# One change to a two-layer transformer kernel: how the last group's expert rows reach the output

## The chip, the cores and the metric

The kernel runs on one core of one Trainium2 chip. The time is device microseconds of one execution. Three runs of the kernel before took 1670.82, 1664.18 and 1670.51 us; their median is 1670.51 us.

## What is computed

Two transformer layers over 32 batches of 164 tokens (36 image patches and 128 text rows) of width 192. The change touches only the last step, a mixture of experts:

```
h = h + moe(layernorm(h))
moe: 5248 tokens in 8 groups of 656 tokens; per group 8 experts, top 2 of each token, capacity 205
  logits = x @ w_router; probs = softmax(logits); gate, idx = top_k(probs, 2)
  each token goes to a slot of each of its two experts (dropped if the expert is full)
  h_e = relu(expert_in @ wi[e]); expert_out = h_e @ wo[e]
  out[token] = sum over its two slots of gate * expert_out[slot]
```

## The kernel before, in words

First a block runs attention, dense layers and second attention over the batches (until about 1084 us). The residual `h` stays in SBUF as 82 partitions x 64 tiles x 192. Then the block with the experts runs over groups g = 0 to 7 (`group_loop`; groups 1 to 5 are a hardware loop, 0, 6 and 7 are written out). Each engine has its own order:

- DVE: `group_stats` and `group_apply` (L501) write the normalized rows of group g+2 to `xg`; `combine(g-1)` (L1510, L1516) adds gate times the gathered rows to `h`, in two halves.
- POOL: `scatter(g+1)`: 16 indirect DMAs (L528) of 82 rows each write `xg` to `slots_in`, a DRAM table with 208 slots per expert and group; then `gather(g-1)`: once all eight experts' outputs of group g-1 have landed in `slots_out`, a copy of the indices (L1399) and 16 indirect DMAs (L1405) fetch rows into `yg`.
- SP: for each expert `load(g, e)` (L1359) brings its 208 rows to `xin` (104 partitions x 2 rows), once the scatter of the group has landed; then `store(g-1)` (L1370) writes `out_g` to `out`.
- PE, for each expert: turn (L1436, needs `xin`), `up` (L1446), `down` (L1466). The turn runs two experts ahead of `down`, so the turn of group 7's expert 0 stands before the `up` of group 6's expert 7.
- ACT, for each expert: copies of turn and up results (L1542, L1548), then `down` (L1558): the copy of the expert's 208 output rows from PSUM to `y[e % 2]` and its store to `slots_out` (L1561).

After group 7, `gather(7)`, `combine(7)` and `store(7)` follow by themselves.

Of the kernel before, what the change touches and what calls it, by code (L numbers as in the profile page):

```python
# [24 lines left out]
HT = T // 2  # L25
# [25 lines left out]
TEXT_ROWS = ((0, NPATCH, NPATCH + 32), (0, NPATCH + 32, HT), (1, 0, 80), (1, 80, HT))  # L51
CONSTS = 16 * len(TEXT_ROWS) + 16
# [12 lines left out]
C_ALL = C_HALF + 8  # L65
# [23 lines left out]
def program(nc, patchesT, txt, tok_w, tok_bias, tok_b, wq, wk, wv, wo, anchor_w, anchors, lam,  # L89
# [14 lines left out]
    slots_in = nc.dram_tensor("slots_in", [ALL_SLOTS, D], F32, kind="Internal").ap()  # L104
# [50 lines left out]
    zeros_src = cut(128, D)  # L155
# [44 lines left out]
    xin = [cut(CT, 2, D) for _ in range(2)]  # L200
# [6 lines left out]
    xg = cut(HT, GT, D)  # L207
# [21 lines left out]
    from_slot = sb("from_slot", [HT, G, TOPK * GT], U32)  # L229
    to_slot_g = sb("to_slot_g", [HT, TOPK * GT], U32)  # L230
# [34 lines left out]
    full = {n: sem(f"{n}_in_psum") for n, _, _ in USES}  # L265
    taken = {n: sem(f"{n}_taken") for n, _, _ in USES}
# [4 lines left out]
    text_in = sem("text_in")  # L271
# [3 lines left out]
    act_setup = sem("act_setup")  # L275
    tok_full = sem("tok_full")
    tok_taken = sem("tok_taken")
    h_emb = [sem("h_first_emb"), sem("h_emb")]
# [11 lines left out]
    p1_made = [sem(f"p1_{u}_made") for u in range(6)]  # L290
# [16 lines left out]
    to_copied = sem("scatter_indices_copied")  # L307
# [6 lines left out]
    out_stored = sem("out_stored")  # L314
    xin_in = [sem(f"xin{n}_in") for n in range(2)]
# [179 lines left out]
    def group_apply(dve, g):  # L495


        wait(dve, scattered, 256 * g)
        dve.wait_ge(xg_rstd, g + 1)
        for t in range(GT):  # L500
            op = nc.vector.tensor_scalar(xg[:, t, :], at(h, 8 * g + t).rearrange("p a d -> p (a d)"),  # L501
                                         g_mv[:, t, 0:1], g_rstd[:, t:t + 1], ALU.subtract, ALU.mult)
        op.then_inc(xg_made, 1)
# [51 lines left out]
    with nc.Block() as blk:  # L555

        @blk.sync
        def _(sp):
# [43 lines left out]
            for b0 in range(8, B, 8):  # L602
                load_text(b0, text_in)
# [3 lines left out]
            sp.wait_ge(pool_setup, 1)  # L607
            sp.dma_start(slots_in.rearrange("(p a) d -> p a d", p=128),
                         zeros_src.unsqueeze(1).to_broadcast([128, ALL_SLOTS // 128, D])).then_inc(zeros_out, 16)
            sp.dma_start(slots_out.rearrange("(p a) d -> p a d", p=128),  # L610
                         zeros_src.unsqueeze(1).to_broadcast([128, ALL_SLOTS // 128, D])).then_inc(zeros_out, 16)
# [6 lines left out]
        def _(pool):  # L618
            P = nc.gpsimd
            P.memset(zeros_src, 0.0).then_inc(pool_setup, 1)  # L620
# [16 lines left out]
            def over_sum1(u, at):  # L637
                wait(pool, inv1_made[u // 2], at(-1))
                rows, inv = p1_rows(u)
                P.tensor_tensor(rows, rows, inv, ALU.mult).then_inc(p1_made[u], 1)  # L640
# [43 lines left out]
        def _(pe):  # L684
# [52 lines left out]
            pe.wait_ge(act_setup, 1)  # L737
# [8 lines left out]
            for m in range(2):  # L746
                q_op = rest(bank[0], wq_s, 0, x1T, 0, 2, m)
                k_op = rest(bank[1], wk_s, 0, x1T, 1, 2, m)
            q_op.then_inc(full["q0"], 1)
# [5 lines left out]
            def body(i):  # L755
# [62 lines left out]
                def probs1(u):  # L818
                    b = free(f"probs1T_{u}")
                    wait(pe, p1_made[u], at(-2))  # L820
                    if u in (2, 4):
                        wait(pe, p1_made[u + 1], at(-2))
# [67 lines left out]
                if runs(i, 2):  # L890
                    wait(pe, taken["x3T"], at(-1))
                    q_bank, k_bank = free("q1"), free("k1")
                    whole(q_bank, w_attn_s, 0, x3T, 0, 2)
                    whole(k_bank, w_attn_s, D, x3T, 1, 2)
                    for m in range(2):
                        q_op = rest(q_bank, w_attn_s, 0, x3T, 0, 2, m)
                        k_op = rest(k_bank, w_attn_s, D, x3T, 1, 2, m)
                    q_op.then_inc(full["q1"], 1)
                    k_op.then_inc(full["k1"], 1)
# [72 lines left out]
                if runs(i, -1):  # L972
                    k_bank = free("k0")
                    whole(k_bank, wk_s, 0, x1T, 1, 2)
                    for m in range(2):
                        q_op = rest(q_bank, wq_s, 0, x1T, 0, 2, m)
                        k_op = rest(k_bank, wk_s, 0, x1T, 1, 2, m)
                    q_op.then_inc(full["q0"], 1)
                    k_op.then_inc(full["k0"], 1)
# [25 lines left out]
        def _(dve):  # L1005
# [14 lines left out]
            dve.wait_ge(consts_in, CONSTS)  # L1020
            V.tensor_copy(mask_bf[:, :], con[0:HT, C_MASK:C_MASK + 4 * HT]).then_inc(vec_setup, 1)
# [64 lines left out]
            def over_sum1(u, at):  # L1086
                wait(dve, inv1_made[u // 2], at(-1))
                rows, inv = p1_rows(u)
                V.tensor_tensor(rows, rows, inv, ALU.mult).then_inc(p1_made[u], 1)
# [35 lines left out]
            def body(i):  # L1125
# [9 lines left out]
                if isinstance(i, int) and i == 3:  # L1135

                    dve.wait_ge(h_emb[1], 96)
                    dve.wait_ge(text_in, 48 * len(TEXT_ROWS))
# [9 lines left out]
                if runs(i, 2):  # L1148
                    need(dve, "q1", at)
                    for odd in range(2):  # L1150
                        op = V.scalar_tensor_tensor(
# [4 lines left out]
                    op.then_inc(taken["q1"], 1)  # L1156
# [98 lines left out]
        def _(act):  # L1255
            A = nc.scalar.activation
            act.wait_ge(consts_in, CONSTS)
            A(ident_bf[:, :], ident[0:HT, 0:HT], ACT.Copy).then_inc(act_setup, 1)
# [90 lines left out]
    with nc.Block() as blk:  # L1349
        @blk.sync  # L1350
        def _(sp):
# [33 lines left out]
            store(G - 1)  # L1385
            sp.wait_ge(out_stored, 64 * G)

        @blk.gpsimd
        def _(pool):
            P = nc.gpsimd  # L1390

            def gather(g):
# [8 lines left out]
                for half in range(2):  # L1401
                    for k in range(TOPK):
                        for t in range(HALF_GT * half, HALF_GT * (half + 1)):
# [4 lines left out]
                                bounds_check=ALL_SLOTS - 1, oob_is_err=False).then_inc(gathered[half], 16)  # L1408

# [4 lines left out]
            def body(g, ahead, behind):  # L1414
# [75 lines left out]
        def _(dve):  # L1490
# [41 lines left out]
            combine(G - 1)  # L1532

        @blk.scalar
        def _(act):
# [43 lines left out]
            for n in range(2):  # L1579
                act.wait_ge(y_out[n], 64 * G)  # L1580
# [13 lines left out]
def constants():  # L1594
# [14 lines left out]
    c[:, C_HALF:C_HALF + 8] = -0.5  # L1609
    return c  # L1610
# [64 lines left out]
```

## Time and profile before

| | us |
|---|---|
| profiled execution, its own time | 1668.73 |
| span of its trace | 1666.7 |
| median of the three runs | 1670.51 |
| PE busy | 1544.1 (93%) |
| DVE, ACT, POOL busy | 872.6, 869.8, 772.6 |

The page's 40 slices are 41.7 us each. Digits are tenths of a slice: PE stands at 9 through nearly all of them and at 0 in the last, in which only POOL (5), DVE (1) and the DMA engines work, and the granted clock of PE is 0.5. In the timeline a row merges neighbours of one line, and a queue's row (SPq, ACTq) counts the issue of transfers, not their landing. "L" numbers are lines of the kernel.

### The profile page before, as it was taken

What the parts mean: (1) busy time and instruction counts of PE and PEld (TensorE: products, weight loads), DVE (VectorE), ACT (ScalarE), POOL (GpSimd) and SP (SyncE); (2) the same over time, 40 slices, a digit from 0 to 9 for tenths busy, and PEclk for the clock granted to TensorE, in tenths of its full rate; (3) what the DMA queues carried; (4) which work ended last, traced back from release to release, by engine and by line L of the source; (5) the groups of instructions that cost most, each with busy time, mean ns of one, the idle gap of its engine ahead of it and who ended that gap; (6) DMA issues with size and microseconds to landing.
All of it is one profiled execution on the core that took longest, in us unless ns stands there. A gap on an engine that the chain in (4) does not pass through costs nothing. (4 is left out here: it accounts for less than half of the span.)

```text
span 1666.7 us, 39919 instructions
## 1 busy us (share of the span) xinstructions
PE 1544.1 (93%) x14640; PEld 1349.3 (81%) x14640; DVE 872.6 (52%) x2553; ACT 869.8 (52%) x3300; POOL 772.6 (46%) x690
## 2 busy tenths in 40 slices
PE   6799999999999999999999997688979999999990
PEld 6678888888888888888888885577969999999990
DVE  2477777777877777778777776461021121110011
ACT  1367677677777776777767763322322332333220
POOL 0134343434443434344434341507786787786235
PEclk9789999999999999999999996689989999999995
DMA  9980000000000000000000001182232333333221
GB/s 251 283 257 2 1 0 0 0 0 0 0 0 0 0 0 0 0 0 0 0 0 0 1 2 37 24 264 64 70 80 70 80 94 71 79 94 74 57 61 41
DMA packets 101304, 85.67 MB, mean 51 GB/s; under 512 B 33032, under 2 KB 94981, under 8 KB 101252
## 3 DMA queue, kind: packets, MB, share of 16 engines
q1 hardware_dynamic: 60996, 58.11, 12.2%
q0 software_dynamic: 32768, 16.63, 4.9%
q10 hardware_dynamic: 7488, 10.23, 1.9%
q8 instruction: 34, 0.56, 0.1%
q14 instruction: 18, 0.15, 0.0%
HBM read 40.80 MB, written 42.76 MB: 50 GB/s over the span
## 5 line engine op out<-in xcount | busy, mean ns | idle before, releaser
L1288 ACT ACTIVATE arena<-bank,arena 82x82 f32<-82x82 f32 (+1 forms) x768 | 263.6, 358 | 117.6 <-DVE arena L1069 117.6
L640 POOL TENSOR_TENSOR arena<-arena 82x492 f32<-82x492 f32 x180 | 178.6, 1005 | 241.7 <-DVE arena L1079 241.7
L1466 PE MATMUL bank<-arena 128*104 128x192 f32 x1536 | 265.2, 329 | 0.0
L1466 PEld LDWEIGHTS bank<-arena 128*104 128x104 f32 x1536 | 245.3, 170 | 15.8 <-issue 15.8
L1262 ACT ACTIVATE arena<-bank 82x492 f32<-82x492 f32 (+1 forms) x318 | 151.0, 525 | 178.3 <-PE bank L829 107.7
L1446 PE MATMUL bank<-arena 128*128 128x208 f32 (+1 forms) x1536 | 234.6, 353 | 0.0
L1446 PEld LDWEIGHTS bank<-arena 128*128 128x128 f32 (+1 forms) x1536 | 203.1, 193 | 16.8 <-issue 16.4
L1405 POOL DMA_INDIRECT arena<-slots_out,from_slot_g x128 | 187.8, 1467 | 46.2 <-issue 44.3
L627 POOL TENSOR_TENSOR arena<-arena,con 82x2 f32<-82x2 f32 x128 | 89.1, 696 | 256.9 <-DVE arena L1035 256.9
L528 POOL DMA_INDIRECT slots_in<-arena,to_slot_g x128 | 180.7, 1412 | 49.2 <-issue 47.2
L1510 DVE SCALAR_TENSOR_TENSOR arena<-arena,h 82x192 f32<-82x192 f32 x64 | 22.5, 411 | 310.2 <-DMA arena<-slots_out,from_slot_g 310.2
L635 POOL TENSOR_TENSOR arena<-arena 82x492 f32<-82x492 f32 x64 | 93.0, 1470 | 155.7 <-DVE arena L1074 155.7
L1548 ACT ACTIVATE arena<-bank 128x416 f32<-128x416 f32 (+1 forms) x256 | 89.5, 437 | 127.5 <-PE bank L1446 127.5
L1288 ACT ACTIVATION_READ_ACCUMULATOR arena<-bank,arena 82x1 f32 x768 | 155.7, 203 | 0.0
L710 PE MATMUL bank<-arena 128*96 128x164 f32 (+1 forms) x896 | 154.1, 314 | 0.0
L1278 ACT ACTIVATE arena<-bank,arena 82x164 f32<-82x164 f32 x384 | 144.7, 392 | 8.9 <-DVE arena L1056 8.9
L1069 DVE TENSOR_REDUCE arena<-bank 82x2 f32<-82x328 f32 (+1 forms) x288 | 125.1, 487 | 44.7 <-PE bank L792 41.0
L952 PE MATMUL bank<-arena 128*82 128x192 f32 x768 | 131.2, 328 | 2.8 <-ACT arena L1321 2.7
L1558 ACT ACTIVATE arena<-bank 104x384 f32<-104x384 f32 x64 | 31.4, 490 | 196.3 <-PE bank L1466 196.3
L710 PEld LDWEIGHTS bank<-arena 128*96 128x96 f32 (+1 forms) x896 | 131.3, 182 | 0.8 <-issue 0.2
L952 PEld LDWEIGHTS bank<-arena 128*82 128x82 f32 x768 | 114.1, 152 | 19.6 <-issue 9.8
L829 PE MATMUL bank<-con,arena 82*82 82x82 f32 x1152 | 106.6, 244 | 9.1 <-DVE arena L1093 8.8
(120 smaller groups left out, 2541.9 us busy)
## 6 DMA issues: line engine op xcount, KB each, us to landing
slots_in<-arena SPq DMA_DIRECT2D x1, 9984.0 KB, 33.5
slots_out<-arena SPq DMA_DIRECT2D x1, 9984.0 KB, 64.6
arena<-slots_in SPq DMA_DIRECT2D x64, 156.0 KB
slots_out<-arena ACTq DMA_DIRECT2D x64, 156.0 KB
arena<-in_wi SPq DMA_DIRECT2D x16, 384.0 KB, 5.9
arena<-in_wo_moe SPq DMA_DIRECT2D x8, 576.0 KB, 7.6
out<-arena SPq DMA_DIRECT2D x16, 240.0 KB
arena<-in_patchesT SPq DMA_DIRECT2D x2, 1296.0 KB, 11.2
```

The costliest lines, as they stand in the source:

```text
L528: nc.gpsimd.indirect_dma_start(out=slots_in, out_offset=bass.IndirectOffsetOnAxis(ap=to_slot_g[:, n:n + 1], axis=0), in_=xg[:, n % GT, :], ...
L640: P.tensor_tensor(rows, rows, inv, ALU.mult).then_inc(p1_made[u], 1)
L710: mm(b[0:wide, m * T:(m + 1) * T], w[:, 1 - half, col + m * wide:col + (m + 1) * wide], xT[:, 1 - half, :], start=(m == 0), stop=False)
L829: op = tr(b[0:HT, j * HT:(j + 1) * HT], src, ident[0:HT, 0:HT])
L952: op = mm(b[0:HT, t * D:(t + 1) * D], hid[:, m, t * HT:(t + 1) * HT], ffn_out_s[:, m, :], start=(m == 0), stop=(m == FM - 1))
L1069: V.tensor_reduce(o, s, AX.X, ALU.max, negate=True).then_inc(nmax1_made[g], 1)
L1262: A(dst, src, ACT.Copy).then_inc(taken[name], 1)
L1278: op = A(p0[:, t, hd, :], bank[r][0:HT, m * T:(m + 1) * T], ACT.Exp, bias=nmax0[:, t, hd:hd + 1], accum_out=sum0[:, t, hd:hd + 1])
L1288: op = A(dst[:, hd, :], bank[r][0:HT, n * w:(n + 1) * w], ACT.Exp, bias=nmax1[:, t, hd:hd + 1], accum_out=sum1[:, t, hd:hd + 1])
L1405: P.indirect_dma_start(out=yg[:, n, :], out_offset=None, in_=slots_out, in_offset=bass.IndirectOffsetOnAxis(ap=from_slot_g[:, n:n + 1], ax ...
L1446: return mm(hid_banks[b][:, k * SLOTS:(k + 1) * SLOTS], wi_s[e][rows, c, m * 128:(m + 1) * 128], xinT[e % 2][rows, c, :], start=start, sto ...
L1466: op = mm(y_banks[e % 2][0:CT, t * D:(t + 1) * D], hidT[e % 2][:, m, t * CT:(t + 1) * CT], wo_moe_s[e][:, m, :], start=(m == 0), stop=(m = ...
```

## The change

- Rows of `slots_in` grow from 192 to 194 numbers (`DW`): the token's row in the output if its group were the last, and its gate. Empty slots hold 1e6 in both. `group_apply` writes both; in group 7 POOL rewrites the gate between the scatters of first and second choices.
- At the start of group 7, ahead of its loads, SP writes the group's `h` to `out` and reads the two extra numbers of all its slots into `slot_meta` (four transfers). POOL turns them into integers, `slot_rows`.
- In group 7 ACT scales the rows of each expert by the gate while it copies them, and doesn't store them. POOL adds them to `out`: two indirect DMAs per expert with an add at the destination (`add_rows`), each expert's after those of the one before have landed. The adds of experts 0 to 3 stand among the 16 gathers of group 6, after each four; 4 to 7 follow.
- `gather(7)`, `combine(7)` and `store(7)` are gone. Semaphores were freed: `q0` and `k0`, `q1` and `k1` share one each for "in PSUM" (and `q1`, `k1` one for "taken"), `p1_made` drops two of six, and the copy to `ident_bf` moves from ACT to DVE.

The diff, its core:

```diff
+DW = D + 2
-    slots_in = nc.dram_tensor("slots_in", [ALL_SLOTS, D], F32, kind="Internal").ap()
+    slots_in = nc.dram_tensor("slots_in", [ALL_SLOTS, DW], F32, kind="Internal").ap()
...
-    full = {n: sem(f"{n}_in_psum") for n, _, _ in USES}
-    taken = {n: sem(f"{n}_taken") for n, _, _ in USES}
+    full = {n: sem(f"{n}_in_psum") for n, _, _ in USES if n not in ("q0", "q1")}
+    taken = {n: sem(f"{n}_taken") for n, _, _ in USES if n != "q1"}
+    for late, early in (("k0", "q0"), ("k1", "q1")):
+        full[early] = full[late]
+    taken["q1"] = taken["k1"]
...
         dve.wait_ge(xg_rstd, g + 1)
+        if isinstance(g, int) and g == 0:
+            nc.vector.tensor_copy(xg[:, :, D], con[0:HT, C_ROW:C_ROW + GT])
+        nc.vector.tensor_copy(xg[:, :, D + 1], gate[:, g, 0, :] if isinstance(g, int) else
+                              gate[:, bass.ds(g, 1), 0, :].rearrange("p a t -> p (a t)"))
...
         for n in range(first, last):
+            if isinstance(g, int) and g == G - 1 and n == GT:
+                pool.wait_ge(scattered, 256 * g + 128)
+                nc.gpsimd.tensor_copy(xg[:, :, D + 1], gate[:, g, 1, :]).then_inc(to_copied, 1)
+                pool.wait_ge(to_copied, G + 1)
...
             def body(g, ahead, behind):
                 sp.wait_ge(scattered, 256 * g + 256)
+                if not ahead:
+                    kept = slice(GT * g, GT * g + GT)
+                    for p0, p1 in ((0, STORE), (STORE, HT)):
+                        sp.dma_start(out_rows[g][p0:p1, :, :], h[p0:p1, kept, :]).then_inc(kept_and_meta, 16)
+                    for t in range(2):
+                        sp.dma_start(slot_meta[:, t, :, :],
+                                     slots_in.rearrange("(n p t) d -> t p n d", t=2, p=CT)[t, :, E * g:E * g + E, D:DW]
+                                     ).then_inc(kept_and_meta, 16)
...
             group_loop(sp, body)
-            store(G - 1)
-            sp.wait_ge(out_stored, 64 * G)
+            sp.wait_ge(out_stored, 64 * (G - 1))
...
+                        if between:
+                            add_rows(between[2 * half + k])
+
+            def add_rows(e):
+                pool.wait_ge(y_taken, E * (G - 1) + 2 * e + 2)
+                if e:
+                    pool.wait_ge(y_added[1 - e % 2], 32 * ((e + 1) // 2))
+                for t in range(2):
+                    P.indirect_dma_start(
+                        out=out.rearrange("b t d -> (b t) d"),
+                        out_offset=bass.IndirectOffsetOnAxis(ap=slot_rows[:, E * t + e:E * t + e + 1], axis=0),
+                        in_=y[e % 2][:, t, :], in_offset=None, bounds_check=B * T - 1, oob_is_err=False,
+                        compute_op=ALU.add).then_inc(y_added[e % 2], 16)
...
+                if not ahead:
+                    pool.wait_ge(kept_and_meta, 64)
+                    P.tensor_copy(slot_rows[:, :].rearrange("p (t e) -> p t e", e=E), slot_meta[:, :, :, 0]).then_inc(to_copied, 1)
+                    pool.wait_ge(to_copied, G + 2)
                 if behind:
-                    gather(g - 1)
+                    gather(g - 1, range(4) if not ahead else ())
 
             group_loop(pool, body)
-            gather(G - 1)
+            for e in range(4, E):
+                add_rows(e)
+            for n in range(2):
+                pool.wait_ge(y_added[n], 32 * (E // 2))
...
-                wait(pe, y_taken, n - 1)
+                wait(pe, y_taken, n - 1 + (e - 1 if isinstance(g, int) and g == G - 1 and e > 1 else 0))
...
             group_loop(dve, body)
-            combine(G - 1)
...
+                if isinstance(g, int) and g == G - 1:
+                    wait(act, y_out[e % 2], 64 * g)
+                    wait(act, y_added[e % 2], 32 * (e // 2))
+                    act.wait_ge(kept_and_meta, 64)
+                    for t in range(2):
+                        A(y[e % 2][:, t, :], y_banks[e % 2][0:CT, t * D:(t + 1) * D], ACT.Copy,
+                          scale=slot_meta[:, t, e, 1:2]).then_inc(y_taken, 1)
+                    return
                 wait(act, y_out[e % 2], 64 * g + 16 * (e // 2))
```

## Rows read from the trace of the kernel before

**Rows 1.** Timeline, the end: start us, length us, engine, line, operation, count [idle before]

```profile
1617.52 8.05 PE L1466 MATMUL bank<-arena 128*104 128x192 f32 x48
...
1625.60 0.49 ACT L1558 ACTIVATE arena<-bank 104x384 f32<-104x384 f32 x1 [3.41 <-PE bank L1466]
...
1628.27 0.19 POOL L1399 COPY from_slot_g<-from_slot 82x16 uint32<-82x16 uint32 x1 [28.11 <-DMA slots_out<-arena]
1629.40 1.49 POOL L1405 DMA_INDIRECT arena<-slots_out,from_slot_g  x1 [0.94 <-POOL from_slot_g L1399]
1631.19 1.46 POOL L1405 DMA_INDIRECT arena<-slots_out,from_slot_g  x1 [0.30 <-issue]
...
1655.91 1.46 POOL L1405 DMA_INDIRECT arena<-slots_out,from_slot_g  x1 [0.30 <-issue]
1660.95 1.40 DVE L1510 SCALAR_TENSOR_TENSOR arena<-arena,h 82x192 f32<-82x192 f32 x4 [11.31 <-DMA arena<-slots_out,from_slot_g]
1662.39 1.40 DVE L1516 SCALAR_TENSOR_TENSOR arena<-arena 82x192 f32<-82x192 f32 x4
```

**Rows 2.** Windows: us, busy (count) of each engine, clock, DMA share, GB/s

```profile
1659.00:1660.00 1.00, 0.00 (x0) 0.00 (x0) 0.00 (x0) 0.00 (x0) 0.00 (x0) 0.50 0.11 42
```

**Rows 3.** Timeline, POOL and ACT at the start of the last group

```profile
1570.93 0.19 POOL L1399 COPY from_slot_g<-from_slot 82x16 uint32<-82x16 uint32 x1 [33.22 <-DMA slots_out<-arena]
...
1572.07 1.48 POOL L1405 DMA_INDIRECT arena<-slots_out,from_slot_g  x1 [0.95 <-POOL from_slot_g L1399]
...
1575.13 0.49 ACT L1558 ACTIVATE arena<-bank 104x384 f32<-104x384 f32 x1 [3.04 <-PE bank L1466]
...
1614.26 0.49 ACT L1558 ACTIVATE arena<-bank 104x384 f32<-104x384 f32 x1 [3.04 <-PE bank L1466]
...
1621.70 0.49 ACT L1558 ACTIVATE arena<-bank 104x384 f32<-104x384 f32 x1 [3.04 <-PE bank L1466]
```

**Rows 4.** Timeline, POOL's last scatter to slots_in of group 7 and the next copy

```profile
1502.57 1.40 POOL L528 DMA_INDIRECT slots_in<-arena,to_slot_g  x1 [0.30 <-issue]
1508.25 0.19 POOL L1399 COPY from_slot_g<-from_slot 82x16 uint32<-82x16 uint32 x1 [4.28 <-issue]
```

**Rows 5.** Timeline, last scatter of group 1 and what its landing released

```profile
1150.77 1.40 POOL L528 DMA_INDIRECT slots_in<-arena,to_slot_g  x1 [0.30 <-issue]
...
1155.01 2.40 DVE L501 TENSOR_SCALAR arena<-h,arena 82x192 f32<-82x192 f32 x8 [28.20 <-DMA slots_in<-arena,to_slot_g]
```

**Rows 6.** DMA queues of stretches 1626:1629, 1629:1645 and 1663.5:1667: packets, MB, share

```profile
q10 hardware_dynamic: 117, 0.16, 19.4%
...
DMA packets 1008, 0.47 MB, mean 30 GB/s; under 512 B 907, under 2 KB 907, under 8 KB 1008
...
q0 software_dynamic: 1008, 0.47, 15.2%
...
q1 hardware_dynamic: 346, 0.25, 27.5%
```

**Rows 7.** Timeline: SP's loads for group 7, and the turn that needs the first

```profile
1544.92 46.52 SPq L1359 DMA_DIRECT2D arena<-slots_in  x8
...
1551.46 0.52 PE L1436 MATMUL bank<-con,arena 104*128 104x104 f32 x4
```

**Rows 8.** Timeline: SP's first load of all, and PE after it

```profile
1084.84 0.76 SPq L1359 DMA_DIRECT2D arena<-slots_in  x2
...
1087.32 0.95 PE L1436 MATMUL bank<-con,arena 104*128 104x104 f32 x4 [2.98 <-DMA arena<-slots_in]
```

**Rows 9.** Timeline: a load behind a store, and PE after it

```profile
1418.79 0.94 SPq L1370 DMA_DIRECT2D out<-arena  x2
...
1420.34 6.95 SPq L1359 DMA_DIRECT2D arena<-slots_in  x3
...
1426.22 0.57 PE L1436 MATMUL bank<-con,arena 104*128 104x104 f32 x4 [0.82 <-DMA arena<-slots_in]
```

**Rows 10.** Timeline: the longest stall of PE in the groups

```profile
1234.36 0.95 PE L1436 MATMUL bank<-con,arena 104*128 104x104 f32 x4 [11.83 <-DMA arena<-slots_in]
```

More of the change, by code:

```diff
@@ L64 @@
 C_HALF = C_BASE + 128
-C_ALL = C_HALF + 8
+C_ROW = C_HALF + 8
+C_ALL = C_ROW + 8
 USES = ([("scores0_0", 0, 0), ("probs1T_0", 3, 3), ("probs1T_1", 3, 4), ("q1", 2, 5), ("k1", 2, 6), ("probs1T_2", 3, 3), ("probs1T_3", 3, 4)]
@@ L154, in program @@
     tok_b_s = cut(PB, D)
-    zeros_src = cut(128, D)
+    zeros_src = cut(128, DW)
     x1 = cut(HT, 2, D)
@@ L199, in program @@
     assert 2 * F + FM * D <= layer0_end
-    xin = [cut(CT, 2, D) for _ in range(2)]
+    xin = [cut(CT, 2, DW) for _ in range(2)]
     xinT = [cut(128, 2, SLOTS) for _ in range(2)]
@@ L206, in program @@
     assert cur[0] >= batch_end
-    xg = cut(HT, GT, D)
+    xg = cut(HT, GT, DW)
+    slot_meta = cut(CT, 2, E, 2)
     yg = cut(HT, TOPK * GT, D)
@@ L229, in program @@
     from_slot = sb("from_slot", [HT, G, TOPK * GT], U32)
+    slot_rows = sb("slot_rows", [CT, E * 2], U32)
     to_slot_g = sb("to_slot_g", [HT, TOPK * GT], U32)
@@ L289, in program @@
     p0_made = [sem(f"p0_{u}_made") for u in range(4)]
-    p1_made = [sem(f"p1_{u}_made") for u in range(6)]
+    p1_made = {u: sem(f"p1_{u}_made") for u in (0, 1, 3, 5)}
     proj_bias_added = sem("proj_bias_added")
@@ L306, in program @@
     xg_made = sem("xg_made")
-    to_copied = sem("scatter_indices_copied")
+    to_copied = sem("scatter_inputs_copied")
     from_copied = sem("gather_indices_copied")
@@ L314, in program @@
     out_stored = sem("out_stored")
+    kept_and_meta = sem("last_group_rows_stored_and_slot_meta_in")
+    y_added = [sem(f"y{n}_added") for n in range(2)]
     xin_in = [sem(f"xin{n}_in") for n in range(2)]
@@ L619, in _ @@
             P = nc.gpsimd
-            P.memset(zeros_src, 0.0).then_inc(pool_setup, 1)
+            P.memset(zeros_src[:, 0:D], 0.0).then_inc(pool_setup, 1)
+            P.memset(zeros_src[:, D:DW], BIG).then_inc(pool_setup, 1)
             P.memset(v1, 0.0).then_inc(pool_setup, 1)
@@ L639, in over_sum1 @@
                 rows, inv = p1_rows(u)
-                P.tensor_tensor(rows, rows, inv, ALU.mult).then_inc(p1_made[u], 1)
+                op = P.tensor_tensor(rows, rows, inv, ALU.mult)
+                if u in p1_made:
+                    op.then_inc(p1_made[u], 1)
             def body(i):
@@ L736, in _ @@
             pe.wait_ge(vec_setup, 2)
-            pe.wait_ge(act_setup, 1)
             pe.wait_ge(x_made[0], 1)
@@ L746, in _ @@
             for m in range(2):
-                q_op = rest(bank[0], wq_s, 0, x1T, 0, 2, m)
+                rest(bank[0], wq_s, 0, x1T, 0, 2, m)
                 k_op = rest(bank[1], wk_s, 0, x1T, 1, 2, m)
-            q_op.then_inc(full["q0"], 1)
             k_op.then_inc(full["k0"], 1)
@@ L819, in probs1 @@
                     b = free(f"probs1T_{u}")
-                    wait(pe, p1_made[u], at(-2))
-                    if u in (2, 4):
-                        wait(pe, p1_made[u + 1], at(-2))
+                    wait(pe, p1_made[u if u < 2 else u | 1], at(-2))
                     for j in range(6):
@@ L895, in body @@
                     for m in range(2):
-                        q_op = rest(q_bank, w_attn_s, 0, x3T, 0, 2, m)
+                        rest(q_bank, w_attn_s, 0, x3T, 0, 2, m)
                         k_op = rest(k_bank, w_attn_s, D, x3T, 1, 2, m)
-                    q_op.then_inc(full["q1"], 1)
                     k_op.then_inc(full["k1"], 1)
@@ L975, in body @@
                     for m in range(2):
-                        q_op = rest(q_bank, wq_s, 0, x1T, 0, 2, m)
+                        rest(q_bank, wq_s, 0, x1T, 0, 2, m)
                         k_op = rest(k_bank, wk_s, 0, x1T, 1, 2, m)
-                    q_op.then_inc(full["q0"], 1)
                     k_op.then_inc(full["k0"], 1)
@@ L1020, in _ @@
             dve.wait_ge(consts_in, CONSTS)
+            V.tensor_copy(ident_bf[:, :], ident[0:HT, 0:HT])
             V.tensor_copy(mask_bf[:, :], con[0:HT, C_MASK:C_MASK + 4 * HT]).then_inc(vec_setup, 1)
@@ L1088, in over_sum1 @@
                 rows, inv = p1_rows(u)
-                V.tensor_tensor(rows, rows, inv, ALU.mult).then_inc(p1_made[u], 1)
+                op = V.tensor_tensor(rows, rows, inv, ALU.mult)
+                if u in p1_made:
+                    op.then_inc(p1_made[u], 1)
             def take_probs(name, dst, src, at):
@@ L1135, in body @@
                 if isinstance(i, int) and i == 3:
-                    dve.wait_ge(h_emb[1], 96)
-                    dve.wait_ge(text_in, 48 * len(TEXT_ROWS))
+                    dve.wait_ge(h_emb[1], 96 + 48 * len(TEXT_ROWS))
                 if runs(i, 0):
@@ L1150, in body @@
                     for odd in range(2):
-                        op = V.scalar_tensor_tensor(
+                        V.scalar_tensor_tensor(
                             out=q1p[:, odd, :, :],
@@ L1257, in _ @@
             act.wait_ge(consts_in, CONSTS)
-            A(ident_bf[:, :], ident[0:HT, 0:HT], ACT.Copy).then_inc(act_setup, 1)
             def take(name, dst, src, at):
@@ L1390, in _, with gather @@
             P = nc.gpsimd
-            def gather(g):
+            def gather(g, between=()):
                 for n in range(2):
@@ L1579, in _ @@
             for n in range(2):
-                act.wait_ge(y_out[n], 64 * G)
+                act.wait_ge(y_out[n], 64 * (G - 1))
 R_START = 13
@@ L1609, in constants @@
     c[:, C_HALF:C_HALF + 8] = -0.5
+    c[:, C_ROW:C_ROW + GT] = (GT * (G - 1) + np.arange(GT))[None, :] * HT + p[:, None]
     return c
```

15 lines of the change are left out of this document (6 added, 9 removed).

## The prediction, made before the result

> **What bounds the kernel now.** I read the page first: PE is busy 93% of the span, and only the last slice has it at 0. So a change of the tail pays in full, and a change on another engine pays only where PE waits. Then the timeline from the last matmul on [rows 1]. PE ends at 1617.52 + 8.05 = 1625.57, ACT's last copy at 1626.09. The stored rows land by 1628.27, when POOL copies the indices. The first gather starts at 1629.40; 16 gathers of 1.46 us, 0.30 apart, end at 1657.37. DVE starts 3.58 us later, at 1660.95, works to 1663.79, and the store ends the span at 1666.7. That is 41.1 us behind PE, and 28.0 of them are POOL's 16 issues. This is what the change attacks.
>
> **The new end, step by step.** Everything behind PE's end goes: gathers, sums, store. In its place stands a chain on POOL. It starts before PE's end, so I count it from the first gather of group 6, at 1572.07 [rows 3].
>
> (1) 16 gathers at a pitch of 1.46 + 0.30 = 1.76 [rows 1]: 28.2 us.
>
> (2) Among them the adds of experts 0 to 3, 8 DMAs. Call the issue of one I. No accumulating DMA is in the trace. The nearest rows are the scatter, 1.40 [rows 4], and the gather, 1.46 [rows 1], both of 82 rows, where an add has 104. Lower end 1.40. Upper end: time in proportion to rows and to three addresses per row (destination read, source read, write) in place of two: 1.40 x 104/82 x 1.5 = 2.7. I take 1.6, near the measured rows: gather and scatter differ by 0.06 though they swap ends, and I expect most of the 1.4 to be fixed. 8 x (1.6 + 0.3) = 15.2 us.
>
> (3) After a wait POOL needs 0.95 us to its next DMA in place of 0.30 (the copy and the first gather, [rows 3]); four times 0.65 = 2.6. It could be 0 where the wait was met long before.
>
> So the last issue of expert 3 ends at 1572.07 + 28.2 + 15.2 + 2.6 - 0.3 = 1617.8.
>
> (4) Call the time from the end of the issue to the landing L. A gather of 82 rows has 3.58 [rows 1], a scatter 1155.01 - 1152.17 = 2.84 [rows 5]. Both carry a part that an add of 104 rows should not have: the gather's 63 KB run at 42 GB/s near its end, with 0.11 of the 16 DMA engines busy, which is two engines [rows 2], 1.5 us. 104 partitions spread wider: a 104-partition store leaves 117 packets, 104 + 13, so 13 engines [rows 6]. A spread scatter would then have about 2.84 - 1.5 + 0.3 = 1.6; for reading the destination and for the add I put 1.0 on top: L = 2.7. Lower end 1.7, upper end 5.0 (on two engines, with the destination read as well: 3.58 + 1.5).
>
> The Trainium skill, page "DMA: Bandwidth & Descriptors", section "Anatomy of one DMA — SWDGE (gpsimd) path", fits a DMA issued by GpSimd with a fixed 2.0 us plus bytes / 436 GB/s; 80 KB would give 2.2 us, and with that as L the end would come 5 x 0.5 = 2.5 us earlier. The traced gather, 3.58, is slower than that fit.
>
> (5) Experts 4 to 7 are serial: POOL waits for the landing before. A period is 0.95 + I + 0.30 + I + L = 7.15, and the last four end at 1617.8 + 2.7 + 4 x 7.15 = 1649.1. PE isn't what they wait for: y of expert 7 would be ready at 1626.1 [rows 1] and is wanted at 1642.
>
> (6) ACT now waits in `down` for the adds of the expert two before, and behind it stand the relus of the next expert. In this schedule y of expert 5 waits for expert 3's adds until 1620.5 (it ran at 1614.26, [rows 3]). The relus of expert 7 stand behind it and delay the last matmuls by about 1 us, but those have 15 us of slack against (5). The saved stores of ACT are hidden anyway.
>
> (7) SP's four new transfers stand ahead of group 7's first load. That load is issued at 1544.92, its turn on PE runs at 1551.46 [rows 7]: 6.5 us. An unhindered load took 2.48 us [rows 8], of which I count 2.0 latency and 0.5 transfer; one 1.5 us behind a store took 5.9 and made PE wait 0.82 [rows 9]. New in front: 504 KB of `h`, at the rate of the last store (27.5% of 16 engines x 3.5 us for 0.25 MB, so 0.96 us; [rows 6]) 2.0 us; and 1664 pieces of 8 bytes, 128 on each of 13 engines. Small packets on POOL's queue cost at most 15.2% x 16 us x 16 / 1008 = 39 ns in the mean, and about 11 ns if the large ones among them go at the store's rate [rows 6]. I take 40, as each is a read of its own: 5.1 us. Landing: 1544.92 + 2.0 + 2.0 + 5.1 + 0.5 = 1554.5, so PE stalls for 3.1 us (0 with 11 ns, 5.7 with 60), and the gathers of group 6 start that much later. POOL's wait for these transfers is over by then.
>
> The Trainium skill, "DMA: Bandwidth & Descriptors", section "Specifications", says that below 512 bytes the DMA engine does a read-modify-write. This speaks against these loads: doubling a mean of 24 ns to 48 would give a stall of 4.2 us in place of 3.1.
>
> (8) Small things: `group_apply` gets a copy of about 0.17 us. It is on the path only in groups 1 to 3, where the chain through POOL makes PE wait 11.83 us [rows 10]: 0.5. In group 7 POOL's new wait for 8 scatters (2.84 + 0.2 + dispatch, some 4 us) falls into its idle 4.28 us before 1508.25 [rows 4]: 0, and up to 1.5 us if that cover is short, but those gathers aren't late for anything. Wider rows add 1% to transfers that are hidden: 0. The shared semaphores let DVE and ACT read q one matmul (about 0.1 us) later; PE asks for both q and k before it goes on: 0. The final notice: 0.2.
>
> **Sum.** End = 1613.8 + 16 I + 5 L, where 1613.8 = 1572.07 + 28.2 + 2.4 + 2.6 - 0.3 + 4 x 1.25 + 3.8 (the 3.8 being 3.1 + 0.5 + 0.2). With I = 1.6 and L = 2.7: 1652.9, 13.8 less than 1666.7. The profiled execution's own time is 1668.73, so 1654.9; the median of the runs is 1.8 above it, so 1656.7. I say 1656.0.
>
> **Rivals.**
> (A) Adds as cheap as a spread scatter: I = 1.4, L = 1.7, no stall of PE: 1613.8 - 3.1 + 22.4 + 8.5 = 1641.6, a time of 1644. For it: gather and scatter hardly differ in issue. Against it: the destination must be read.
> (B) The adds land late: L = 4.5 to 5.0 at I = 1.6 to 2.0, as they run on two engines like the 82-row DMAs. 1613.8 + 16 x 1.8 + 5 x 4.8 = 1666.6, a time of 1669, no change. For it: two engines in [rows 2]. Against: the 13 in [rows 6].
> (C) Slower: POOL's issue grows with rows and with a second read address, I = 2.7 at all 16 adds. With L = 3.0: 1613.8 + 43.2 + 15 = 1672.0, a time of 1675; with L = 5, 1685. It decides from I = 2.46 on (at L = 2.7, where 16 I + 5 L = 52.9). For it: the trace has no row that bounds I from above. Against: busy POOL time per DMA looks fixed.
> (D) The 8-byte loads take far longer, a stall of 10 us: 1652.9 + 7 = 1660, a time of 1663.
>
> **How the numbers follow.** Forecast 0.45 (1647 to 1662, I 1.4 to 1.8, L 2.2 to 3.6); A 0.12; B 0.14; C 0.22; D 0.07. About 0.5%, or 8.4 us, is what a measurement here can tell from no change: 1662.1 and 1678.9 are the bounds. Faster: forecast, A and 0.03 of D, 0.60. Same: B, the rest of D and 0.02 of C, 0.20. Slower: the rest of C, 0.20. The range reaches from A's side, 1643, over B and D into C, 1680, and leaves out some 0.2.
>
> **What would show it.** In the trace after: the start-to-start time of the adds (I + 0.30, so 1.9 in a pair); the period of the last four pairs (7.15); the idle time of PE's turn near 1551 (3.1); the end of expert 3's adds near 1621; POOL idle, not issuing, for about half of the last 29 us. A period above 11 would make the prediction wrong, as would adds that wait for PE.

## The result and the profile after

The changed kernel took 1650.3 us in the median (4 runs, 1645.35 to 1651.08) against 1668.53 for the one before (4 runs), a ratio of 0.9888 with a 95% interval of 0.9857 to 0.9918. In a second series beside other kernels the ratio was 0.991 (0.9881 to 0.9939), 1652.57 against 1668.65. So the medians differ by 18.2 and 16.1 us, and the intervals reach from 13.7 to 23.9 us in the first series and from 10.2 to 19.9 in the second. The forecast was 1656.0 in a range of 1643 to 1680, with 13.8 us less of span than in the profiled execution before.

The page of the changed kernel; the last slice now has PE at 4, since a slice is 41.1 us and PE works into it:

```profile
span 1643.6 us, 39931 instructions
...
PE 1540.4 (94%) x14640; PEld 1344.9 (82%) x14640; DVE 868.8 (53%) x2546; ACT 870.8 (53%) x3307; POOL 775.2 (47%) x692
...
PE   6799999999999999999999997769879999999994
...
POOL 0234344343434434444343432606687777876365
```

The profiled execution took 1645.35 us and is the fastest of its series: 23.1 us less of span than before. The tail accounts for 19.8 of them. The timeline of the changed kernel from the first gather of group 6 (L1425) through the adds (L1438), with ACT's scaling of expert 5's rows (L1602), answers to [rows 1, 3]:

```profile
1568.94 1.48 POOL L1425 DMA_INDIRECT arena<-slots_out,from_slot_g  x1 [0.95 <-POOL from_slot_g L1419]
...
1574.25 1.46 POOL L1425 DMA_INDIRECT arena<-slots_out,from_slot_g  x1 [0.31 <-issue]
...
1576.01 1.67 POOL L1438 DMA_INDIRECT out<-arena,slot_rows  x1 [0.30 <-issue]
...
1579.93 1.50 POOL L1425 DMA_INDIRECT arena<-slots_out,from_slot_g  x1 [0.30 <-issue]
...
1611.25 1.62 POOL L1438 DMA_INDIRECT out<-arena,slot_rows  x1 [0.30 <-issue]
...
1614.22 8.05 PE L1507 MATMUL bank<-arena 128*104 128x192 f32 x48
1614.97 0.73 ACT L1602 ACTIVATE arena<-bank,arena 104x192 f32<-104x192 f32 x2 [7.05 <-DMA out<-arena,slot_rows]
...
1615.71 1.60 POOL L1438 DMA_INDIRECT out<-arena,slot_rows  x1 [2.84 <-ACT arena L1602]
...
1622.14 1.61 POOL L1438 DMA_INDIRECT out<-arena,slot_rows  x1 [2.91 <-ACT arena L1602]
...
1628.47 1.60 POOL L1438 DMA_INDIRECT out<-arena,slot_rows  x1 [2.81 <-ACT arena L1602]
...
1634.87 1.60 POOL L1438 DMA_INDIRECT out<-arena,slot_rows  x1 [2.88 <-DMA out<-arena,slot_rows]
1636.78 1.60 POOL L1438 DMA_INDIRECT out<-arena,slot_rows  x1 [0.30 <-issue]
```

PE ends at 1614.22 + 8.05 = 1622.27 and the span at 1643.6, 21.3 us later, where it was 41.1. In the first part nothing waits: 16 gathers and 8 adds follow at 0.30 us, and expert 3's adds end at 1612.87. From there each expert's adds wait for the landing of those before: POOL is idle for 2.8 to 2.9 us ahead of expert 4's to 7's adds, and their starts are 6.3 to 6.4 us apart. ACT waits 7.05 us at 1614.97 and PE waits for nothing. While the last pair of adds runs, the 16 DMA engines are busy to 0.64 (1637 to 1638 us), so at least ten of them work for an add. The view of the adds' line gives their time from the start of the issue to landing:

```profile
L1438 POOL DMA_INDIRECT out<-arena,slot_rows x16: 1599/1617/1670, 1576.0 to 1636.8; - x16
...
DMA to landing us min/median/max: 3.5/3.6/4.0
```

The other 3.3 us of difference stand before PE's end, and 3.1 of them before the last group's gathers, which start at 1568.94 for 1572.07. The runs below say whether that is the change.

The four new transfers of SP and the load behind them (answering to [rows 7]), and the turn on PE that needs it:

```profile
1542.20 0.85 SPq L1391 DMA_DIRECT2D out<-h  x2
1543.09 1.95 SPq L1393 DMA_DIRECT2D arena<-slots_in  x2
1545.09 43.06 SPq L1372 DMA_DIRECT2D arena<-slots_in  x8
```
```profile
1548.11 0.58 PE L1477 MATMUL bank<-con,arena 104*128 104x104 f32 x4 [1.20 <-DMA arena<-slots_in]
```

The transfers are issued from 1542.20, the first load at 1545.09, and PE waits 1.20 us. In the DMA queues' view of 1545:1547 the 8-byte pieces pass:

```profile
DMA packets 1831, 0.16 MB, mean 81 GB/s; under 512 B 1684, under 2 KB 1831, under 8 KB 1831
...
q1 hardware_dynamic: 1831, 0.16, 76.9%
```

1684 small packets took at most 0.769 x 2 us x 16 = 24.6 us of engine time, 14.6 ns each.

POOL in group 7's scatter, for [rows 4]: the last of the first eight scatters, the rewrite of the gates with its wait, the next scatter, and the next gather's copy of indices, with 2.11 us of idle time left where there were 4.28:

```profile
1483.74 1.40 POOL L544 DMA_INDIRECT slots_in<-arena,to_slot_g  x1 [0.30 <-issue]
1488.74 0.19 POOL L542 COPY arena<-arena 82x8 f32<-82x8 f32 x1 [3.60 <-DMA slots_in<-arena,to_slot_g]
1490.17 1.42 POOL L544 DMA_INDIRECT slots_in<-arena,to_slot_g  x1 [1.24 <-issue]
...
1505.62 0.19 POOL L1419 COPY from_slot_g<-from_slot 82x16 uint32<-82x16 uint32 x1 [2.11 <-issue]
```

These 2.11 us are not time to spare. That copy waits for ACT's last store of group 5, which is issued at 1505.36 in the kernel before and at 1500.65 in the changed one:

```profile
1505.36 0.32 ACTq L1561 DMA_DIRECT2D slots_out<-arena  x1
...
1500.65 0.32 ACTq L1609 DMA_DIRECT2D slots_out<-arena  x1
```

Before, the copy followed the store by 2.89 us (1508.25), now by 4.97. So the gathers of group 5 start 2.1 us later against the work of PE and ACT. DVE's sums and the store of group 5 follow them, and SP issues that store ahead of its transfers for group 7. From the moment when SP is free for these to PE's need of the first load there were 6.54 us (1544.92 to 1551.46, [rows 7]); now there are 4.71 (1542.20 to 1548.11 - 1.20).

### The profile page after: what moved, and what is told of

Same layout as the page of the kernel before. It is cut to its first block and busy times, and to the rows that moved or that the text cites. A ratio compares the mean times of both kernels' runs of the same rounds, so it can differ in the third digit from the quotient of the medians.

```text
span 1643.6 us, 39931 instructions
## 1 busy us (share of the span) xinstructions
PE 1540.4 (94%) x14640; PEld 1344.9 (82%) x14640; DVE 868.8 (53%) x2546; ACT 870.8 (53%) x3307; POOL 775.2 (47%) x692
## 3 DMA queue, kind: packets, MB, share of 16 engines
q0 software_dynamic: 33024, 16.67, 5.4%
## 5 line engine op out<-in xcount | busy, mean ns | idle before, releaser
L1487 PEld LDWEIGHTS bank<-arena 128*128 128x128 f32 (+1 forms) x1536 | 201.0, 191 | 16.3 <-issue 16.1
L1425 POOL DMA_INDIRECT arena<-slots_out,from_slot_g x112 | 164.4, 1468 | 40.7 <-issue 38.9
L1551 DVE SCALAR_TENSOR_TENSOR arena<-arena,h 82x192 f32<-82x192 f32 x56 | 19.8, 411 | 265.8 <-DMA arena<-slots_out,from_slot_g 265.8
L1606 ACT ACTIVATE arena<-bank 104x384 f32<-104x384 f32 x56 | 27.5, 490 | 171.7 <-PE bank L1507 171.7
## 6 DMA issues: line engine op xcount, KB each, us to landing
slots_in<-arena SPq DMA_DIRECT2D x1, 10088.0 KB, 62.6
```

Source lines behind the costliest of these rows:

```text
L1425: P.indirect_dma_start(out=yg[:, n, :], out_offset=None, in_=slots_out, in_offset=bass.IndirectOffsetOnAxis(ap=from_slot_g[:, n:n + 1], ax ...
L1487: return mm(hid_banks[b][:, k * SLOTS:(k + 1) * SLOTS], wi_s[e][rows, c, m * 128:(m + 1) * 128], xinT[e % 2][rows, c, :], start=start, sto ...
```

## The experiments

A number "behind PE" is the end of the span less the end of PE's last matmul, both from the same trace; "from the first gather" is the end of the span less the start of the first gather of group 6. They leave out differences between executions in the first 1550 us, which reach 11 us here (the first gather starts at 1568.94 in one trace and at 1579.93 in another of the same code up to there). For the changed kernel they are 21.3 (20.8 in the second series) and 74.7 (74.1).

**The shared semaphores alone**, on the kernel before.

```diff
+    for late, early in (("k0", "q0"), ("k1", "q1")):
+        full[early] = full[late]
+    taken["q1"] = taken["k1"]
```

> The kernel before with only the shared semaphores and the copy to ident_bf on DVE; the experts' part is untouched. Theory 1 (the gain is the new tail): no difference that can be measured, within 3 us of before, and the first load of the experts' part within 1 us of the 1084.8 us of before. Rival (some 3 us of the gain come from fewer waits in the batches, as the first load of the changed kernel came at 1082.7): 2 to 4 us faster.

1668.59 against 1668.39 us in the median of 10 and 19 runs; ratio 1.0008 (0.9993 to 1.0024). The first load of the experts' part came at 1084.37. No effect. The changed kernel has this load at 1082.7 in both its profiles, but the kernels below that share its code up to there have it at 1083.7 to 1087.9, so this is no gain of the change either.

**The preparation with the old tail.**

```diff
-            for e in range(4, E):
-                add_rows(e)
+            gather(G - 1)
...
+            combine(G - 1)
...
+            store(G - 1)
```

> The changed kernel with its preparation (wide rows, the four transfers of SP, POOL's rewrite of the gates, the shared semaphores) but the old tail: all eight stores, gather, combine and store of group 7. Theory 1: the end is 41 us behind PE's end as before, the whole 0 to 2 us slower than before (a stall of about 1.2 us at group 7's first turn). Rival (the preparation is itself faster): 3 us or more faster than before.

1672.52 us, ratio 1.0022 (1.0003 to 1.0041): the preparation costs 0.5 to 6.8 us (the medians are 4.1 apart), rather more than the 0 to 2 expected, and is no gain. The tail stands as before: the span of 1664.2 ends 40.7 us behind PE.

```profile
1615.47 8.05 PE L1506 MATMUL bank<-arena 128*104 128x192 f32 x48
...
1627.33 1.48 POOL L1427 DMA_INDIRECT arena<-slots_out,from_slot_g  x1 [0.94 <-POOL from_slot_g L1421]
```

Against the kernel before these two runs leave nothing of the gain outside the tail.

**Loads first.** SP issues group 7's loads of experts 0 and 1 ahead of the four transfers.

```diff
                 for e in range(E):
                     load(g, e)
+                    if not ahead and e == 1:
+                        keep()
```

> The changed kernel, with group 7's loads of experts 0 and 1 issued ahead of SP's four new transfers. Theory 1: PE's idle 1.2 us before group 7's first turn goes to 0 and the whole is 1.2 us faster than the changed kernel, 19 to 20 us faster than before. Rival (the stall is not from these transfers): the 1.2 us stay.

PE has no wait at group 7's first turn any more, so it was for these transfers that it had waited 1.2 us. The median, 1652.95 us (ratio 0.9916, 0.9888 to 0.9943), is not below the changed kernel's: 1.2 us are less than these series tell apart.

**Two gathers ahead of each expert's adds** (four ahead of each of the first four before), with loads first.

```diff
-                        if between:
-                            add_rows(between[2 * half + k])
+                            done[0] += 1
+                            if between:
+                                for e, count in enumerate((2, 4, 6, 8, 10, 12, 14, 16)):
+                                    if count == done[0]:
+                                        add_rows(e)
```

> The changed kernel with two gathers of group 6 ahead of the adds of each of the eight experts, in place of four ahead of each of the first four, and the two loads first. Theory 1 (the last four experts' adds expose landing plus dispatch, 2.85 us each): nothing is exposed but for the last, expert 7's adds start near 1624 with a first gather at 1569, and the whole is about 8 us faster than the changed kernel, 26 us faster than before; the combine and store of group 6 end about as late as the last adds. Rival (POOL is bound by the issue of its DMAs alone): the order makes no difference beyond 1 us.

1642.08 us, ratio 0.985 (0.9822 to 0.9877), 10.9 us less than loads first alone beside it. It ends 14.0 us behind PE and 67.3 from the first gather, where loads first alone has 74.2; these 6.9 us are what the traces show of the 8 expected. The timeline shows why: two gathers fill the 2.9 us for which POOL sat idle while an add landed, and the next add starts with no wait:

```profile
1616.53 1.62 POOL L1444 DMA_INDIRECT out<-arena,slot_rows  x1 [0.30 <-issue]
1618.46 1.50 POOL L1428 DMA_INDIRECT arena<-slots_out,from_slot_g  x1 [0.30 <-issue]
1620.26 1.49 POOL L1428 DMA_INDIRECT arena<-slots_out,from_slot_g  x1 [0.30 <-DMA out<-arena,slot_rows]
...
1622.06 1.65 POOL L1444 DMA_INDIRECT out<-arena,slot_rows  x1 [0.30 <-issue]
```

So idle landings, not POOL's issue alone, made the changed kernel's end.

**All adds behind all gathers.**

```diff
-                    gather(g - 1, range(4) if not ahead else ())
+                    gather(g - 1)
...
-            for e in range(4, E):
+            for e in range(E):
```

> The changed kernel with all 16 gathers of group 6 ahead of the first add. Theory 1: gathers end at 1569 + 28 = 1597, then eight serial periods of 6.4 end at 1597 + 51 = 1648, and the whole is about 7 us slower than the changed kernel (landings of four more experts exposed, 2.8 each, less what y waits for). Rival (adds and gathers cost the same POOL time wherever they stand): within 1 us of the changed kernel.

1657.90 us in one run; 81.3 us from the first gather, 6.6 more than the changed kernel. Periods are 6.3 to 6.5 for all of experts 1 to 7. It also moved PE: ACT's y of expert 2 waits for the adds of expert 0, and behind ACT a turn of PE waited 8.9 us.

**Two chains.** Odd experts are added into rows of `slots_out` that nobody reads, so that only the adds two before must have landed; odd experts are missing from the output.

```diff
-                if e:
-                    pool.wait_ge(y_added[1 - e % 2], 32 * ((e + 1) // 2))
+                if e > 1:
+                    pool.wait_ge(y_added[e % 2], 32 * (e // 2))
...
-                        out=out.rearrange("b t d -> (b t) d"),
+                        out=slots_out if e % 2 else out.rearrange("b t d -> (b t) d"),
```

> The changed kernel with the odd experts' rows added into rows of slots_out that nobody reads any more, so that each expert's adds wait for those two before only (odd experts are missing from the output). Theory 1 (serial landings set the end): adds of experts 4 to 7 follow at 3.8 to 4.2 us in place of 6.4, limited by POOL's issue and by ACT's scaling, which waits for the adds two before; the end comes 4 to 7 us earlier. Rival (accumulating DMAs queue behind one another anyway): the end stays within 1 us.

1637.94 us in one run; 64.3 us from the first gather, 10.4 less, beyond the 4 to 7 expected: four periods of 6.4 became four of 3.8, 4 x 2.6. POOL doesn't pause:

```profile
1621.74 1.60 POOL L1438 DMA_INDIRECT slots_out<-arena,slot_rows  x1 [0.30 <-DMA out<-arena,slot_rows]
...
1623.64 1.60 POOL L1438 DMA_INDIRECT out<-arena,slot_rows  x1 [0.31 <-issue]
...
1627.46 1.60 POOL L1438 DMA_INDIRECT slots_out<-arena,slot_rows  x1 [0.30 <-issue]
```

**A plain write in place of the add.**

```diff
-                        compute_op=ALU.add).then_inc(y_added[e % 2], 16)
+                        ).then_inc(y_added[e % 2], 16)
```

> The changed kernel with the rows written instead of added (no add at the destination), same rows, waits and order; group 7's output is then only the last written row. Theory 1 (an add costs like a plain scatter of 104 rows, most of the period is issue and fixed latency): issue 1.50 to 1.60 in place of 1.60, landing 1.6 to 1.9 us after the issue in place of 2.1, period 5.8 to 6.2 in place of 6.4. Rival (reading the destination makes up most of the latency): landing near 1.2, period 5.3 or less.

```profile
1626.18 1.00 POOL L1438 DMA_INDIRECT out<-arena,slot_rows  x1 [2.83 <-DMA out<-arena,slot_rows]
1627.48 1.00 POOL L1438 DMA_INDIRECT out<-arena,slot_rows  x1 [0.30 <-issue]
...
DMA to landing us min/median/max: 2.4/2.4/3.5
```

1644.31 us in one run. The issue takes 1.00 us, not 1.5 to 1.6, which neither theory had. From the start of the issue to landing a written DMA takes 2.4 us in the median, an added one 3.6, so behind the end of the issue it is 1.4 for 2.0. The idle time to the next expert is 2.3 to 2.8 us (mean 2.49) for 2.8 to 2.9 (mean 2.86), and the periods are 4.6 to 5.1. The rival's period of 5.3 or less came, but mostly by the issue: of the 1.6 us that a period lost in the mean, 1.2 are two issues. So the add costs 0.6 us of POOL's issue per DMA and 0.4 to 0.6 us of landing. And 104 rows are issued faster than the 82 of the scatter (1.40, [rows 4]), which nothing in the prediction allowed for.

**Adds of 82 partitions.** The slots on partitions 82 to 103 are left out.

```diff
-                        out_offset=bass.IndirectOffsetOnAxis(ap=slot_rows[:, E * t + e:E * t + e + 1], axis=0),
-                        in_=y[e % 2][:, t, :], in_offset=None, bounds_check=B * T - 1, oob_is_err=False,
+                        out_offset=bass.IndirectOffsetOnAxis(ap=slot_rows[0:HT, E * t + e:E * t + e + 1], axis=0),
+                        in_=y[e % 2][0:HT, t, :], in_offset=None, bounds_check=B * T - 1, oob_is_err=False,
```

> The changed kernel with adds of the first 82 partitions alone (slots on partitions 82 to 103 are left out of the sum). Theory 1 (104 rows spread over 13 DMA engines, 82 over two): issue falls a little, to about 1.5, but landing rises from 2.1 to about 3.5 to 4.5, and the period from 6.4 to 7.5 or more. Rival (spread does not matter, fewer rows are faster): landing 2.1 or less, period 6.2 or less.

1682.38 us in one run, beside 1669.15 for the kernel before. From the first gather it is 100.9 us, where the changed kernel has 74.7 and the kernel before 94.6 (1666.7 - 1572.07): this is slower than the gathers it replaced. Nor is it much less work: the slots left out are mostly empty, and the whole kernel moves 68,422 packets of 512 bytes or more for 68,521 in the changed kernel.

```profile
1647.01 2.38 POOL L1438 DMA_INDIRECT out<-arena,slot_rows  x1 [5.96 <-ACT arena L1602]
...
1657.80 2.38 POOL L1438 DMA_INDIRECT out<-arena,slot_rows  x1 [5.73 <-ACT arena L1602]
```

Issue 2.38 to 2.46, idle 5.7 to 6.1, periods 10.8 to 11.3 us. The median from the start of the issue to landing is 7.0 us. The rise of the landing was expected (to 3.5 to 4.5; it is 7.0 - 2.4 = 4.6), the rise of the issue was not: I had expected 1.5.

**The last wait on SP.**

```diff
-            for n in range(2):
-                pool.wait_ge(y_added[n], 32 * (E // 2))
...
+            for n in range(2):
+                sp.wait_ge(y_added[n], 32 * (E // 2))
```

The first text is for the changed kernel itself, run again beside this one and the two that follow; the second is for the edit.

> The changed kernel itself, on the same chip as the three beside it. Both theories: 16 to 20 us faster than before, issue 1.60 us, period 6.4 us, landing 2.1 us, and about 21 us from PE's end to the end of the span.

> The changed kernel, with the last wait for the adds on SP's queue and none on POOL. In the changed kernel 5.2 us lie between the end of POOL's last issue and the end of the span, though the last packets move within 2. Theory 1 (the rest is what POOL needs to leave the program behind its last wait): the 5.2 fall to 2.5 to 3.5, 2 to 3 us faster than the changed kernel. Rival (it is the landing of the add itself): 5.2 as before.

```profile
1642.07 1.60 POOL L1440 DMA_INDIRECT out<-arena,slot_rows  x1 [0.31 <-issue]
```

The changed kernel again was 16.1 us faster than the one before, with issues of 1.60 us and an end 20.8 us behind PE, as expected. With the edit the last issue ends at 1643.67 and the span at 1647.2, 3.5 us for 5.1 in the changed kernel beside it. So 1.6 us lay behind POOL's last wait. The medians are 1648.63 and 1652.57; their ratios, 0.9878 (0.9853 to 0.9904) and 0.991, overlap. The remaining 3.5 exceed the 2.0 of the landing; what the other 1.5 are stays open.

**Rows in 96 partitions.** Every scatter and gather gets 14 more rows whose index is out of bounds, so nothing moves for them; the output stays whole.

```diff
+WR = 96
-    yg = cut(HT, TOPK * GT, D)
+    yg_all = cut(WR, TOPK * GT, D)
+    yg = yg_all[0:HT]
...
+            P.memset(to_slot_all[64:WR, :], 1000000).then_inc(pool_setup, 1)
+            P.memset(from_slot_all[64:WR, :], 1000000).then_inc(pool_setup, 1)
...
-                in_=xg[:, n % GT, :], in_offset=None, bounds_check=ALL_SLOTS - 1,
+                in_=xg_all[:, n % GT, :], in_offset=None, bounds_check=ALL_SLOTS - 1,
```

> The changed kernel, with every scatter and gather of 82 rows made one of 96, the 14 new rows with an index out of bounds, so that nothing moves for them. Theory 1 (the issue time of an indirect DMA goes by the rows that one of the DMA engines gets, 41 of 82 and 8 of 104, since a plain write of 104 rows took 1.00 us and of 82 rows 1.40): issue falls from 1.40 and 1.46 to about 1.0, landings by about 1 us; POOL's chain of gathers, with the last four periods as they are, ends some 7 us earlier against PE or is then bound by PE, and the stall of PE of about 10 us near 1230 shrinks by half or more. The whole 8 to 14 us faster than the changed kernel. Rival (issue goes by something else, as the kind of operand): issue 1.4 to 1.5 as before, no gain.

1620.41 us, ratio to the kernel before 0.9716 (0.9688 to 0.9744): 32.2 us less than the changed kernel beside it, twice the gain of the change and well beyond the 8 to 14 expected. POOL's groups of instructions, scatter and gather:

```profile
L548 POOL DMA_INDIRECT slots_in<-arena,to_slot_g x128 | 120.4, 941 | 44.3 <-issue 37.2 <-POOL to_slot_g L533 6.3 <-POOL arena L546 0.8
L1434 POOL DMA_INDIRECT arena<-slots_out,from_slot_g x112 | 110.5, 987 | 40.8 <-issue 34.8 <-POOL from_slot_g L1428 5.4 <-ACT arena L1611 0.6
```

Means of 0.941 and 0.987 us for 1.414 and 1.468. The end is 16.5 us behind PE for 20.8, 4.3 us where some 7 were expected. The rest came earlier, where I had sized it too small: PE ends 24.7 us earlier (1600.68 for 1625.38). Its waits for loads from 1120 us on, 22.1 us in the changed kernel beside it, are gone; the loads wait for POOL's scatters.

**All together**: two gathers ahead of each expert's adds, loads first, 96 rows, the last wait on SP.

> All together: two gathers before each expert's adds, loads first, 96 rows, last wait on SP. Theory 1: with gathers at 1.3 us a piece POOL's work for an expert is 2 x 1.3 + 2 x 1.9 = 6.4 us, less than PE's 7.8, so the adds follow PE and the span ends 8 to 10 us behind PE's end (14 in the kernel with two gathers before each and 82 rows); 16 to 22 us faster than the changed kernel. Rival: 14 us behind PE's end as without the 96 rows, and 8 us faster than the changed kernel.

1617.73 us, ratio 0.9695 (0.967 to 0.972): the fastest, 34.8 us under the changed kernel beside it where 16 to 22 were expected, and 12.3 us behind PE. Its margin over the 96 rows alone (2.7 us) is within the intervals; in the traces it is 12.3 against 16.5 us behind PE.

```profile
1595.67 8.05 PE L1520 MATMUL bank<-arena 128*104 128x192 f32 x48
...
1603.45 1.60 POOL L1455 DMA_INDIRECT out<-arena,slot_rows  x1 [0.31 <-issue]
...
1608.01 1.66 POOL L1455 DMA_INDIRECT out<-arena,slot_rows  x1 [0.30 <-issue]
...
1609.97 1.81 POOL L1455 DMA_INDIRECT out<-arena,slot_rows  x1 [0.30 <-issue]
```

PE ends at 1603.72, and expert 7's adds start 4.3 us later. Expected were 8 to 10 us behind PE; DVE's sums for group 6 now end at 1612.07, later than the adds' issue at 1611.78, so the old path of gather, sum and store is as late as the new one.

## Why the prediction was right, and where its steps missed

The time lay in the range and the direction was right, by the mechanism named. The median is 5.7 us below the 1656.0: three terms were too long and the end was too short, and L came out at 2.0, below the 2.2 to 3.6 that the forecast's own branch allowed and above rival A's 1.7. The terms, in the prediction's order:

- **(1), (5) The chain.** It was there as described. The end was a serial chain on POOL; two chains and two gathers between show it from both sides. From the first gather to the last landing 77.0 us were forecast and 71.4 measured (1568.94 to 1636.78 + 3.6).
- **(2) I = 1.6.** The size was right (1.60 to 1.67), its reason was not. I took most of the issue for fixed and set the upper end by rows times addresses. The runs give 1.00 for 104 written rows, 1.40 for 82, 1.60 for 104 added and 2.4 for 82 added: the 82-row forms are dearer although they have fewer rows. The slower rival (C), 2.7 for 104 rows, did not come. A price near it (2.4) shows only with 82 partitions, against its reason that more rows cost more.
- **(3) 0.65 after a wait.** Missed by its whole size: inside the gathers the adds start after 0.30, as the waits were met. The lower bound came, 2.6 us less. The part with the gathers took 43.9 us for 45.7, so some 0.8 us went back to the adds and the gathers behind them (1.62 to 1.67 and up to 1.72 in place of 1.6 and 1.46).
- **(4) L = 2.7.** Mis-sized: 2.0 (3.6 less the issue of 1.6). Both of its parts were too large: a plain write of 104 rows lands in 1.4 where I had 1.6, and the add puts 0.4 to 0.6 on top where I had 1.0. The spread over many engines was right (at least ten). Periods were 6.4 instead of 7.15, and with the landing ahead of the first this is 3.8 us. The rule of 2.0 us plus bytes from the Trainium skill, page "DMA: Bandwidth & Descriptors", section "Anatomy of one DMA — SWDGE (gpsimd) path", would have given an estimated 2.2 here and was nearer than my sum from the 82-row rows. It does not hold for every indirect DMA here: the plain write landed 1.4 behind its issue (2.4 from its start), the add of 82 partitions 4.6 (7.0 from its start).
- **(6)** ACT waited 7.05 us, as said. PE did not wait, and the delay of about 1 us that I had put on its last matmuls did not come (they take 8.05 us as before). The cover is real: with all adds behind the gathers PE waits 8.9 us.
- **(7) The stall at group 7.** Right in kind, 1.2 instead of 3.1 us, but by two misses of opposite sign. From the first of the four transfers (1542.20) to the turn (1548.11) 5.9 us passed, and 9.6 were forecast; 3.2 of this is the 8-byte piece, at most 15 ns and not 40. With the 6.5 us between SP and PE that I had read from [rows 7] there would have been no stall. But only 4.7 were left, by (8). The Trainium skill, page "DMA: Bandwidth & Descriptors", section "Specifications", puts a read-modify-write on pieces below 512 bytes; a doubled price of 48 ns doesn't show in this case, where a piece takes 15 ns or less.
- **(8)** "Those gathers aren't late for anything" failed. POOL's new wait didn't fit into the idle 4.28 us: the gathers of group 5 started 2.1 us later against ACT's last store, beyond the 1.5 allowed for. With them the store of group 5 came later, which SP issues ahead of group 7's transfers, and so 1.8 us of the slack of (7) went. By these numbers it is why PE waited at all, and the preparation with the old tail fits: there the copy came 3.97 us behind the store, 5.7 us of slack were left for 6.1 of transfers, and PE waited 0.36. Why the copy starts 2.11 us behind the last scatter stays open. The final notice was not 0.2: 5.2 us lie between the last issue and the end of the span, 3.2 beyond the landing. The shared semaphores cost nothing.

Of the profile's 9.3 us below the forecast span of 1652.9, a first gather 6.7 us earlier than assumed and a chain 5.6 us shorter stand against an end 3.0 us longer. Of these 6.7, 3.6 are the stall and the copies as I had added them, though 1.2 of stall did occur. The rest, 3.1 or up to 4.3, lies within what executions differ by: in the second profiled execution of the changed kernel the first gather starts at 1572.09, as before the change (1572.07, [rows 3]).

What the prediction did not see is the larger matter. It read "two engines" off a gather [rows 2] and used it for the landing alone. The number of partitions also moves POOL's issue time, and so all 256 indirect DMAs of the kernel before.

## What to carry to other kernels

Look at the number of partitions of an indirect DMA, and try padding it with out-of-bounds rows: 82 rows to 96 made each issue a third shorter, and on top of the changed kernel saved more than the change under study. On the kernel before it was not tried. Accumulating transfers that must be serial cost their landing each time, so put independent work (here two gathers) between them rather than four ahead and none behind. Before replacing sums by accumulating transfers, look at the partition count: with adds from 82 partitions the same change was slower than the kernel before, 100.9 us for 94.6 from the first gather, in one run.

## What had not been expected of the hardware

- POOL's issue time: 0.94 to 0.99 us for 96 rows, 1.00 for 104, 1.40 and 1.46 for 82; with an add 1.60 for 104 and 2.4 for 82. That it goes by the rows on the busiest engine (41 of 82, 8 of 104) fits the partition counts tried, but not the price of an add.
- The packets of POOL's queue offer a second reading. The lines below are from the kernel before, the changed one, the plain write, the adds of 82 partitions and the 96 rows. 256 DMAs of 82 rows make 128 packets each; with 240 of them in the next three kernels, an add of 104 rows makes 144 ((33024 - 240 x 128) / 16), a plain write 48 and an add of 82 rows 672; a scatter or gather of 96 rows makes 32. The issue times rise in this order: 0.94 to 0.99 us (32 packets), 1.00 (48), 1.40 and 1.46 (128), 1.60 (144), 2.4 (672). No run here parts the two readings, so that the partition count matters is shown, and why is not.
- An add at the destination lengthens POOL's issue by 0.6 us (104 rows) and the landing by 0.4 to 0.6.
- Filling the table `slots_in` at the start takes 62.6 us with rows of 776 bytes and took 33.5 with 768, as the page's list of issues shows. It is hidden here, under 1000 us of other work.

```profile
q0 software_dynamic: 32768, 16.63, 4.9%
...
q0 software_dynamic: 33024, 16.67, 5.4%
...
q0 software_dynamic: 31488, 16.67, 5.0%
...
q0 software_dynamic: 41472, 16.66, 5.5%
...
q0 software_dynamic: 9984, 16.13, 4.2%
```
```profile
slots_in<-arena SPq DMA_DIRECT2D x1, 10088.0 KB, 62.6
```
